# A matrix exponential from the square of the skew matrix: twelve product rounds instead of fourteen, in an 8-core conditioned transformer block

## The chip, the cores and the metric

The kernel runs on all 8 cores of one Trainium2 chip. The two sequences of 1024 tokens are cut into 8 pieces of 256 tokens, one for each core; four cores share a sequence, and each computes what it needs of the whole sequence by itself. The cores exchange nothing. The metric is the device time of one execution in microseconds (us), which the slowest of the 8 cores sets.

## The reference, cut to what matters

```python
def _rotation(cond, W, b):
    v = silu(cond) @ W.T + b                     # 2016 angles
    A = zeros((2, 64, 64)); A[upper] = v; A[lower] = -v
    return expm(A)                               # a 64 x 64 rotation for each sequence
U, _ = qr(P)                                     # P is 288 x 64
R = _rotation(cond, W, b)
z = einsum('btn,nd->btd', x, U)
x = x + einsum('btd,nd->btn', z @ R - z, U)      # tokens rotated in the plane of U
...
xn = ln(x) * (1 + sc_msa) + sh_msa               # then one transformer block of width 288:
qkv = xn @ w_qkv + b_qkv                         # attention with 16 heads, layer norms
...                                              # of q and k, and an MLP of width 1152
```

The change is in how `expm(A)` is computed. Only `expm(A) - I` is needed, since `z @ R - z` is.

## The kernel before, in words

Every engine has its program in one function, and waits on semaphores written out by hand; nothing is scheduled automatically.

**The elimination.** The QR factor is not computed column by column over 288 rows. From P'P (64 x 64) and the top of P the kernel runs two linked eliminations, called z and m, in 8 blocks of 8 steps. A block's 8 steps are small VectorE (DVE) instructions on 64 partitions, with a square root and a scaled row on ScalarE (ACT) beside them (L712, L717). Between blocks there is a trip through TensorE (PE): `update_z` (L1072) turns the block's rows, DVE copies them out (`keep_z_rows`, L1706 to L1708), PE subtracts the product (L1086, L1087), and `rep_z` (L1061) spreads the next block's square back to all partitions. `update_m` and `rep_m` do the same for m, four slots later. PE takes its instructions in the order of the program, so whatever stands ahead of `update_z` in it has to be done first. When all blocks are done DVE writes W_sb (L1826), PE multiplies it with the exponential in three steps (L1348, L1352, L1355), and DVE keeps the result as KT_two (L1831); the tokens' rotation (`rotate`, L1360) starts from that.

**What PE does beside it.** The loop at L1327 goes over the 8 blocks. In each, `beside_elimination(b)` (L1300) does some other work first. `short_parts` (L1275) is a queue of single matmuls: angles, coordinates, the basis times the weights, and then the *input passes* (L1193, recorded at L1208 and L1211), 126 matmuls of 288 columns that make 18 tiles of q, k and v. `gap(n)` (L1290) takes the next n from that queue, so the numbers in `GAPS` (L70) and `ROUND_GAPS` (L73) say how many matmuls stand between two steps of the other work. What is left of the 126 passes at the end is done by `fill` in the stage after the elimination (L1349, L1353, L1356, L1449, L1465, L1468). `keep_clock` (L1295) issues matmuls of the identity with no other use.

**The exponential.** The angles come from PE, go through the DMA queue and become the skew matrix S, scaled by 2**-8 (`keep_skew`, L849, keeps S and -S side by side). It takes 14 *rounds*. A round is a group of fp32 matmuls of 64 x 64 blocks on PE (`expm_round`, L1247) and one ACT instruction that copies the result out of PSUM (`keep_x`, L854). Each round works on a pair of 64 x 64 matrices, one the transpose of the other. Rounds 0 to 5 are Horner steps of the degree-six polynomial, one degree a round; rounds 6 to 13 square the result 8 times as 2X + XX, which keeps the identity out. A round of 0 to 4 or 6 to 12 is one *wide* matmul (64 x 64 by 64 x 128, with a multiple of the identity on one side, L1263 or L1261) and two *narrow* ones (64 x 64 by 64 x 64, L1267). Every fp32 matmul is recorded as two instructions. Round 5 has the two narrow ones alone; round 13 needs one half of the pair (L1256, L1257).

The rounds are spread over blocks 4 to 7 of the elimination by hand. `EXPM_BLOCKS` (L71) says which rounds stand in `beside_elimination` of blocks 4 to 7, each followed by `ROUND_GAPS[b - 4]` matmuls of the queue. `EXPM_TRIPS` (L72) names the one round between `rep_z` and `update_m` of blocks 4, 5 and 6. So the order is 0, 1, [2], 3, 4, 5, [6], 7, 8, 9, [10], 11, 12, 13, with the trips' rounds in brackets. `EXPM_SLOTS` (L64) says at which slot of ACT's own program each `keep_x` stands; ten slots belong to a block, so slots 60 to 69 are block 6. ACT also evacuates the input passes (`keep_a0`, slots in `A0_SLOTS`, L84). The multiples of the identity are made once by GpSimd (POOL) at the start of the kernel (L482, L483).

Of the kernel before, what the change touches and what calls it, by code (L numbers as in the profile page):

```python
# [15 lines left out]
ALU = mybir.AluOpType  # L16
# [5 lines left out]
D = 64  # L22
# [27 lines left out]
NEWTON_STEPS = 2 + 3 * NEWTONS  # L50
SCORE_BOUND = 60.0
SCALE = 64.0
SQUARINGS, TAYLOR = 8, 6
ROUNDS = SQUARINGS + TAYLOR
BLK = 8
BLOCKS = D // BLK
CYCLE = BLK + 3
# [3 lines left out]
CHAIN_SLOTS = CYCLE * BLOCKS + M_LAG  # L61
WEIGHT_SLOTS = (33, 34, 35, 36, 37, 39, 41, 48, 49, 52)

EXPM_SLOTS = (46, 47, 50, 55, 56, 57, 60, 65, 66, 67, 70, 75, 76, 77)  # L64
ROW_LOADS = 16 * 8
RESID_X2, RESID_STATS = 2, 4
TURNED_ROWS, TURNED_NORM = QT, 2 * QT
ROW_STEPS, ROW_SHIFTED, ROW_TURNED = 5, 2, 3

GAPS = ((0, 0, 0, 0, 0, 0), (0, 1, 1, 3, 1, 1), (0, 1, 1, 3, 1, 1), (3, 1, 1, 3, 1, 1), (0, 2, 2, 2, 2, 2)) + ((0, 2, 2, 3, 2, 2),) * 3  # L70
EXPM_BLOCKS = (range(0, 2), range(3, 6), range(7, 10), range(11, ROUNDS))  # L71
EXPM_TRIPS = (2, 6, 10)  # L72
ROUND_GAPS = (3, 5, 5, 8)  # L73


CHAIN_IDLE = ((7, 0, 1, 5, 3, 1, 2), (4, 14, 2, 1, 3, 1, 3), (4, 10, 0, 1, 3, 0, 0), (0, 10, 0, 4, 0, 0, 1)) + ((0, 0, 0, 0, 0, 0, 0),) * 4
# [15 lines left out]
def build(nc, x_own, x_t, cond_t, P, P_t, W_fold, b_fold, w_mod, b_mod_cols, b_mod, w_qkv, b_qkv, g_q, g_k,  # L92
          w_proj, b_proj, w1, b1_cols, w2, b2, out):
    with ExitStack() as ctx:
        def sb(name, shape, dt=F32):
            return ctx.enter_context(nc.sbuf_tensor(name, shape, dt))

        def sem(name):
            return ctx.enter_context(nc.semaphore(name))

        ps = ctx.enter_context(nc.psum_tensor("ps", [P128, 8, 512], F32))
# [4 lines left out]
        eye = ident[0:D, 0:D]  # L106
# [6 lines left out]
        neg_half = sb("neg_half", [P128, 16])  # L113
        minus_cols = sb("minus_cols", [P128, 3])
        sign_x, weight_signs, neg_scale = sb("sign_x", [P128, 1]), sb("weight_signs", [P128, 1]), sb("neg_scale", [P128, 3])
        scaled_i = sb("scaled_i", [D, 5, D])
        flip = sb("flip", [D, D])
        neg_i = sb("neg_i", [32, 32])
        fold_up, fold_low = sb("fold_up", [32, D]), sb("fold_low", [32, D])
# [3 lines left out]
        def cut(arena, at, *shape, dt=F32, rows=P128):  # L123
            n = int(np.prod(shape)) // (1 if dt == F32 else 2)
            view = arena[0:rows, at:at + n]
            if dt != F32:
                view = view.bitcast(dt)
            if len(shape) == 1:
                return view
            names = "abcd"[:len(shape)]  # L130
            return view.rearrange(f"p ({' '.join(names)}) -> p {' '.join(names)}", **dict(zip(names, shape)))
# [121 lines left out]
        lowT, neg_lowT = sb("lowT", [D, D]), sb("neg_lowT", [D, 32])  # L253
        a_expm = sb("a_expm", [P128, GROUPS * P128])
        skew, X, E = cut(a_expm, 0, 2, D, rows=D), cut(a_expm, 2 * D, 2, 2, D, rows=D), cut(a_expm, 6 * D, D, rows=D)
        turn_by = cut(a_expm, 0, GROUPS, P128)

        Z, AT = ps[0:D, 0, 0:D], ps[0:D, 0, D:2 * D]
# [21 lines left out]
        vparts_ready, lowT_ready, skew_psum, skew_ready, xp_psum = sem("vparts_ready"), sem("lowT_ready"), sem("skew_psum"), sem("skew_ready"), sem("xp_psum")  # L280
        xp_kept, g_step, k_psum, k_kept, zk_psum = sem("xp_kept"), sem("g_step"), sem("k_psum"), sem("k_kept"), sem("zk_psum")
# [151 lines left out]
        def _(pool):  # L433
            n_const = 0

            def step(ins):
                nonlocal n_const
                n_const += 1
                ins.then_inc(const_step, 1)
                pool.wait_ge(const_step, n_const)  # L440
# [38 lines left out]
            for m, sign in ((fold_up, 1), (fold_low, -1)):  # L479
                step(pool.memset(m[:, :], 1.0))  # L480
                step(select(m[:, :], ALU.is_gt, 0.0, 0, [[sign, D]], -sign))
            for j in range(5):  # L482
                step(pool.tensor_scalar(scaled_i[:, j, :], eye, float(j + 2), None, ALU.mult))  # L483
            pool.memset(lowT[:, :], 0.0).then_inc(const_ready, 1)
            step(pool.memset(ident16[:, :], 0.0))
            select(ident16[:, :], ALU.not_equal, 1.0, 0, [[-1, P128]], 1).then_inc(const_ready, 1)
# [203 lines left out]
        def _(act):  # L690
# [34 lines left out]
            def copy(to, src, signal, scale=1.0):  # L725
                act.activation(to, src, ACT.Copy, scale=scale).then_inc(signal, 1)  # L726
# [125 lines left out]
                    act.activation(skew[:, m, :], ps[0:D, 3, 0:D], ACT.Copy, scale=sign * 2.0 ** -SQUARINGS).then_inc(skew_ready, 1)  # L852

            def keep_x(n):  # L854
                j = TAYLOR - n
                act.wait_ge(xp_psum, n + 1)
                if n == ROUNDS - 1:
                    copy(E[:, :], ps[0:D, 3, 0:D], xp_kept)
                else:
                    copy(X[:, n % 2, :, :], ps[0:D, 3, 0:2 * D].rearrange("p (m j) -> p m j", m=2), xp_kept,  # L860
                         1.0 / j if j > 1 else 1.0)

            def scale_w1(c, high):
                rows = P128 if c < 2 else REM3
# [29 lines left out]
            def beside_elimination(slot):  # L894
# [43 lines left out]
                if slot in WEIGHT_SLOTS:  # L938
# [5 lines left out]
                    else:  # L944
                        scale_w2(n - 7)
                if slot in EXPM_SLOTS:
                    keep_x(EXPM_SLOTS.index(slot))
                for n, at in enumerate(A0_SLOTS):
# [85 lines left out]
            last = slice(P128, 2 * P128)  # L1034
            for c in range(3):
                rows = P128 if c < 2 else REM3
# [14 lines left out]
        def _(pe):  # L1051
# [194 lines left out]

            def expm_round(n):  # L1247

                j = TAYLOR - n
                if n == 0:  # L1250
                    pe.wait_ge(skew_ready, 2)
                else:
                    pe.wait_ge(xp_kept, n)
                if n == ROUNDS - 1:
                    old = X[:, (n - 1) % 2, :, :]
                    pe.matmul(ps[0:D, 3, 0:D], scaled_i[:, 0, :], old[:, 0, :], start=True, stop=False, skip_group_check=True)  # L1256
                    pe.matmul(ps[0:D, 3, 0:D], old[:, 1, :], old[:, 0, :], start=False, stop=True, skip_group_check=True).then_inc(xp_psum, 1)  # L1257
                    return
                both = ps[0:D, 3, 0:2 * D].rearrange("p (m j) -> p m j", m=2)
                if n >= TAYLOR:  # L1260
                    pe.matmul(both, scaled_i[:, 0, :], X[:, (n - 1) % 2, :, :], start=True, stop=False, skip_group_check=True)  # L1261
                elif j > 1:
                    pe.matmul(both, scaled_i[:, j - 2, :], eye.unsqueeze(1).broadcast_to([D, 2, D]), start=True, stop=False, skip_group_check=True)  # L1263
                for m in range(2):
                    old = eye if n == 0 else X[:, (n - 1) % 2, m, :]
                    left = skew[:, m ^ 1, :] if j >= 1 else X[:, (n - 1) % 2, m ^ 1, :]
                    mm = pe.matmul(ps[0:D, 3, D * m:D * m + D], left, old, start=(j == 1 and m == 0), stop=True, skip_group_check=True)  # L1267
                mm.then_inc(xp_psum, 1)

            def input_passes(n):  # L1270
# [19 lines left out]
            def gap(n):  # L1290

                for _ in range(n):
                    next(short)
# [6 lines left out]
            def beside_elimination(b):  # L1300
# [11 lines left out]
                else:  # L1312
                    if b == 4:
# [4 lines left out]
                        gap(1)  # L1318
                    for n in EXPM_BLOCKS[b - 4]:
                        expm_round(n)  # L1320
                        gap(ROUND_GAPS[b - 4])
                    if b == 6:
# [4 lines left out]
            for b in range(BLOCKS):  # L1327
# [5 lines left out]
                if b + 1 < BLOCKS:  # L1333
# [4 lines left out]
                    if b >= 4:  # L1338
                        expm_round(EXPM_TRIPS[b - 4])
                    gap(gaps[3])  # L1340
# [9 lines left out]
            pe.wait_ge(k_kept, 1)  # L1350
            pe.wait_ge(xp_kept, ROUNDS)
            pe.matmul(ps[0:D, 2, D:2 * D], E[:, :], WT[:, :], start=True, stop=True).then_inc(k_psum, 1)  # L1352
# [17 lines left out]
            def tile(t):  # L1370
                return slice(P128 * t, P128 * t + P128)
# [166 lines left out]
            for half in range(2):  # L1538
                pe.wait_ge(oacc_ready, half + 1)
                for j in range(QT):  # L1540
                    for g in (2 * half, 2 * half + 1):
                        mm = pe.matmul(ps[:, j, P128 * g:P128 * g + P128], o_acc[:, g, tile(j)], turn_by[:, g, :], start=True, stop=True)  # L1542
# [40 lines left out]
            for j in range(QT):  # L1583
                for m in range(FF):
                    if j == 0:
                        pe.wait_ge(hid_step, 2 * m + 2)
                    for i, (h, w) in enumerate(((hid_h, w2_h), (hid_h, w2_l), (hid_l, w2_h))):
                        mm = pe.matmul(ps[:, 6 + j, 0:H], h[:, m, tile(j)], w[:, m, :], start=(m == i == 0), stop=(m == FF - 1 and i == 2))  # L1588
# [585 lines left out]
```

## Time and profile before

| | |
|---|---|
| time, median of 3 runs | 236.46 us (234.92, 236.46, 237.31) |
| time of the profiled execution | 236.36 us |
| its span on the slowest core (core 4) | 234.5 us |
| spans of the 8 cores | 229.8 to 234.5 us |
| busy on core 4: PE, DVE, ACT, POOL | 202.5, 154.4, 131.3, 68.6 us |
| instructions | 4831 |

The span runs from the first to the last instruction of a core; the time also holds what lies around it, 1.86 us here. The profile is of core 4 unless a row says otherwise. The clock given for PE is the share of full speed that it was granted: 1.00 is 2.4 GHz, 0.50 is 1.2 GHz. PE busy times are modelled ends of pipelined matmuls. In the chain of waits each row is a start, a length and what the chain went through in it; in the timeline each row is a start, a duration, the engine, the line, the operation, output and input, and in brackets the idle time before it with what ended it.

### The profile page before, as it was taken

To read this page: it belongs to the slowest core of one execution; us is meant where nothing else is said; L and a number is where in the kernel's file an instruction comes from. 1 tells how busy PE (TensorE), PEld (TensorE's weight loads), DVE (VectorE), ACT (ScalarE), POOL (GpSimd) and SP (SyncE) were. 2 spreads that over 40 slices of the span, in tenths; PEclk is the share of its full clock that TensorE was granted. 3 is DMA by queue.
4 is the path that set the end of the run, shared out by engine and by line. 5 is a ranking of instruction groups with operands and counts; after the bars stand their busy time and mean duration, and the time that the engine had idled before them with its cause. 6 is when DMAs were issued, how large, how long until landed. Compare 5 with 4: busy or idle time off the path is not lost.

```text
span 234.5 us, 4831 instructions; the slowest of 8 cores (229.8 to 234.5 us)
## 1 busy us (share of the span) xinstructions
PE 202.5 (86%) x1521; PEld 127.9 (55%) x1521; DVE 154.4 (66%) x799; ACT 131.3 (56%) x364; POOL 68.6 (29%) x159
## 2 busy tenths in 40 slices
PE   1909999999984998899999997979989996796894
PEld 1805869766561553456666554645334331785783
DVE  0793695569897757568778639799887512278662
ACT  2731573399999539834445325683768887013420
POOL 2770065000079704130101103234444661014000
PEclk9985555899997555555555598599999999589999
DMA  1999999989397789730002000000000000000001
GB/s 23 188 243 312 207 231 263 193 67 260 79 268 56 27 62 115 85 39 4 1 0 19 3 0 0 1 0 3 3 0 4 0 6 4 6 0 0 3 0 52
DMA packets 9125, 16.57 MB, mean 71 GB/s; under 512 B 2110, under 2 KB 6887, under 8 KB 8808
## 3 DMA queue, kind: packets, MB, share of 16 engines
q1 hardware_dynamic: 7592, 13.48, 28.2%
q0 software_dynamic: 1504, 2.73, 9.8%
q8 instruction: 14, 0.23, 0.4%
q14 instruction: 15, 0.12, 0.2%
HBM read 12.43 MB, written 0.29 MB: 54 GB/s over the span
## 4 chain that ended last, share of the span: by engine, by line
PE 54%; ACT 16%; DVE 11%; issue 9%; DMA 6%; SPq 1%; POOL 1%; POOLq 0%; ACTq 0%; DVEq 0%
PE ps L1208 9%; PE ps L1298 7%; DMA a_mod<-in_w_mod 6%; PE ps L1442 4%; PE ps L1588 3%; PE ps L1109 3%; PE ps L1580 3%; PE ps L1428 2%; PE ps L1267 2%; ACT a_prob L1013 2%; DVE a L1864 2%; PE ps L1211 2%; PE ps L1542 2%; PE ps L1261 2%; PE ps L1368 1%
## 5 line engine op out<-in xcount | busy, mean ns | idle before, releaser
L1298 PE MATMUL ps<-ident 128*128 128x128 f32 x230 | 41.2, 336 | 0.0
L1298 PEld LDWEIGHTS ps<-ident 128*128 128x128 f32 x230 | 35.9, 239 | 4.8 <-issue 4.1
L1013 ACT ACTIVATE a_prob<-ps 128x1024 f32<-128x1024 f32 x32 | 31.4, 1027 | 10.2 <-PE ps L1428 10.2
L1208 PE MATMUL ps<-a_wh,a_x 128*128 128x288 f16 x72 | 24.4, 409 | 0.0
L1442 PE MATMUL ps<-a_prob,a_x 128*32 128x256 f32 x256 | 20.2, 391 | 1.0 <-POOL a_x L649 0.8
L726 ACT ACTIVATE a<-ps 128x288 f32<-128x288 f32 (+7 forms) x28 | 10.4, 387 | 14.2 <-PE ps L1551 7.9
L722 ACT ACTIVATE r_rows<-z_blk,inv_root 64x9 f32<-64x9 f32 (+3 forms) x64 | 18.3, 287 | 0.0
L715 ACT ACTIVATE inv_root<-z_rcp 64x1 f32<-64x1 f32 x64 | 12.5, 195 | 10.1 <-DVE z_rcp L1625 9.7
L1644 DVE SCALAR_TENSOR_TENSOR z_blk<-z_prod,z_rcp,z_blk 64x63 f32<-64x63 f32 (+6 forms) x56 | 14.8, 265 | 0.9
L1208 PE MATMUL ps<-a_wh,a_prob 128*128 128x288 f16 x36 | 14.8, 410 | 0.0
L1428 PE MATMUL ps<-a_mod 64*128 64x256 f16 x128 | 13.7, 273 | 0.8 <-DVE a_mod L1936 0.6
L1697 DVE SCALAR_TENSOR_TENSOR m_blk<-m_prod,m_rcp,m_blk 64x64 f32<-64x64 f32 (+6 forms) x56 | 13.9, 248 | 0.4
L1654 DVE SCALAR_TENSOR_TENSOR m_pos<-m_blk 64x9 f32<-64x9 f32 (+7 forms) x63 | 10.1, 161 | 4.1 <-ACT m_blk L710 3.0
L1667 DVE SCALAR_TENSOR_TENSOR w_rows<-m_pos,m_rest 64x9 f32<-64x9 f32 (+7 forms) x63 | 10.8, 172 | 2.2
L1634 DVE TENSOR_TENSOR z_prod<-z_blk 64x63 f32<-64x63 f32 (+6 forms) x56 | 10.9, 194 | 1.9 <-ACT z_blk L701 1.9
L1708 DVE COPY z_rows<-ps 8x192 f32<-8x192 f32 x7 | 2.4, 344 | 14.1 <-PE ps L1081 14.1
L1208 PEld LDWEIGHTS ps<-a_wh,a_x 128*128 128x128 f16 x72 | 8.4, 124 | 5.2 <-issue 1.2
L1109 PE MATMUL ps<-a_mod,silu 96*32 96x288 f32 x36 | 6.2, 687 | 5.4 <-DMA a_mod<-in_w_mod 5.4
L1625 DVE RECIPROCAL z_rcp<-z_blk 64x1 f32<-64x1 f32 x64 | 9.7, 152 | 1.1
L1681 DVE TENSOR_TENSOR m_prod<-m_blk,w_rows 64x64 f32<-64x64 f32 (+6 forms) x56 | 10.4, 186 | 0.0
L1673 DVE RECIPROCAL m_rcp<-w_rows 64x1 f32<-64x1 f32 x63 | 9.6, 152 | 1.1
L544 POOL TENSOR_TENSOR inv_sq<-inv_root 64x8 f32<-64x8 f32 x8 | 3.1, 387 | 24.0 <-ACT inv_root L715 23.9
(331 smaller groups left out, 476.9 us busy)
## 6 DMA issues: line engine op xcount, KB each, us to landing
a_prob<-in_W_fold SPq DMA_DIRECT2D x1, 2304.0 KB, 26.8
a_mod<-in_w_mod SPq DMA_DIRECT2D x1, 1944.0 KB, 13.2
a_prob<-in_w SPq DMA_DIRECT2D x1, 1296.0 KB, 6.5
a_x<-in_x_own SPq DMA_DIRECT2D x1, 1152.0 KB, 31.9
a_mod<-in_w SPq DMA_DIRECT2D x1, 1152.0 KB, 14.3
a_x<-in_x_t SPq DMA_DIRECT2D x1, 1024.0 KB, 15.2
a_w<-in_w_qkv SPq DMA_DIRECT2D x1, 864.0 KB
a_w<-a_prob POOLq DMA_DIRECT2D x3, 216.0 KB, 6.1
```

Of the source, the lines that this page charges most:

```text
L715: act.activation(inv_root[:, s:s + 1], z_rcp[:, s:s + 1], ACT.Sqrt).then_inc(z_root, 1)
L722: act.activation(r_rows[:, b % 2, k, k:BLK + 1], z_blk[:, b % Z_SLOTS, k, k:BLK + 1], ACT.Copy, scale=inv_root[:, s:s + 1]).then_inc(r_row ...
L1013: act.activation(prob[:, n % SLOTS, :], ps[:, slot:slot + 2, :].rearrange("p a q -> p (a q)"), ACT.Exp, scale=HD ** -0.5).then_inc(exp_don ...
L1109: mm = pe.matmul(ps[32 * g:32 * g + 32, bank, 0:H], silu[:, k, :], w_mod_sb[:, k, H * blk:H * blk + H], start=(k == 0), stop=(k == NC - 1) ...
L1208: pe.matmul(to, xs[:, c, tokens], w[:, c, cols], start=(pas == 0), stop=False)
L1298: pe.matmul(ps[:, bank, 0:P128], ident[:, :], ident[:, :], start=True, stop=True)
L1428: mm = pe.matmul(ps[:, 2 * (n % 2) + e, OWN * h:OWN * h + OWN], k_op[rows, 2 * u + h, tile(t)], q_op[rows, 2 * u + h, :], start=True, stop ...
L1442: mm = pe.matmul(ps[32 * h:32 * h + 32, 4 + u // 2, OWN * (u % 2):OWN * (u % 2) + OWN], v_op[:, t, HG * u + h, :], prob[:, n % SLOTS, at:a ...
L1634: dve.tensor_tensor(z_prod[:, 0:n, 0:n + 2], blk[:, k + 1:BLK, k:k + 1].broadcast_to([D, n, n + 2]), blk[:, k:k + 1, k + 1:BLK + 2].broadc ...
L1644: dve.scalar_tensor_tensor(out=rest, in0=z_prod[:, 0:n, 0:n + 2], scalar=z_rcp[:, s:s + 1], in1=rest, op0=ALU.mult, op1=ALU.subtract, reve ...
L1667: dve.scalar_tensor_tensor(out=w_rows[:, k, k:BLK + 1], in0=m_pos[:, k:BLK + 1], scalar=2.0, in1=m_rest[:, k:BLK + 1], op0=ALU.mult, op1=A ...
L1697: dve.scalar_tensor_tensor(out=rest, in0=m_prod[:, 0:n, 0:n], scalar=m_rcp[:, s:s + 1], in1=rest, op0=ALU.mult, op1=ALU.subtract, reverse1 ...
```

## The change

The polynomial is evaluated from S squared, in four rounds: round 0 makes SS (one narrow matmul, half a pair, kept as `skew_sq`); round 1 makes I/24 + S/120 + SS/720 as three wide matmuls; round 2 makes I/2 + S/6 + SS X as three wide ones; round 3 makes S + SS X as two wide ones. Since the same left operand serves both halves of the pair, the product with SS is one wide matmul where the Horner step had two narrow ones. Rounds 4 to 11 are the eight squarings, as before: one wide and two narrow, and the last one half of the pair.

POOL makes six multiples of the identity, not five. `keep_x` no longer scales. The order becomes 0, 1, [2], 3, 4, 5, [6], 7, 8, [9], 10, 11: block 6 has two rounds in `beside_elimination` where it had three, and block 7 two where it had three. In block 6 each is followed by 7 matmuls of the queue, not 5 (14 in all, not 15); in block 7 by 12, not 8 (24 in all, as before).

```diff
-SQUARINGS, TAYLOR = 8, 6
-ROUNDS = SQUARINGS + TAYLOR
+SQUARINGS, POLYNOMIAL = 8, 4
+ROUNDS = SQUARINGS + POLYNOMIAL
+FRACTIONS = (2, 1 / 2, 1 / 6, 1 / 24, 1 / 120, 1 / 720)
+TWICE, HALF_I, SIXTH, BY_24, BY_120, BY_720 = range(6)
...
-EXPM_SLOTS = (46, 47, 50, 55, 56, 57, 60, 65, 66, 67, 70, 75, 76, 77)
+EXPM_SLOTS = (46, 47, 50, 55, 56, 57, 60, 65, 66, 70, 75, 76)
...
-EXPM_BLOCKS = (range(0, 2), range(3, 6), range(7, 10), range(11, ROUNDS))
-EXPM_TRIPS = (2, 6, 10)
-ROUND_GAPS = (3, 5, 5, 8)
+EXPM_BLOCKS = (range(0, 2), range(3, 6), range(7, 9), range(10, ROUNDS))
+EXPM_TRIPS = (2, 6, 9)
+ROUND_GAPS = (3, 5, 7, 12)
...
+        skew_sq = cut(a_expm, 7 * D, D, rows=D)
...
-            for j in range(5):
-                step(pool.tensor_scalar(scaled_i[:, j, :], eye, float(j + 2), None, ALU.mult))
+            for j, f in enumerate(FRACTIONS):
+                step(pool.tensor_scalar(scaled_i[:, j, :], eye, f, None, ALU.mult))
...
             def keep_x(n):
-                j = TAYLOR - n
                 act.wait_ge(xp_psum, n + 1)
-                if n == ROUNDS - 1:
+                if n == 0:
+                    copy(skew_sq[:, :], ps[0:D, 3, 0:D], xp_kept)
+                elif n == ROUNDS - 1:
                     copy(E[:, :], ps[0:D, 3, 0:D], xp_kept)
                 else:
-                    copy(X[:, n % 2, :, :], ps[0:D, 3, 0:2 * D].rearrange("p (m j) -> p m j", m=2), xp_kept,
-                         1.0 / j if j > 1 else 1.0)
+                    copy(X[:, n % 2, :, :], ps[0:D, 3, 0:2 * D].rearrange("p (m j) -> p m j", m=2), xp_kept)
...
+                both = ps[0:D, 3, 0:2 * D].rearrange("p (m j) -> p m j", m=2)
+                units = eye.unsqueeze(1).broadcast_to([D, 2, D])
+                old = X[:, (n - 1) % 2, :, :]
+
+                def add(left, right, first=False, last=False):
+                    return pe.matmul(both, left, right, start=first, stop=last, skip_group_check=True)
+
                 if n == 0:
                     pe.wait_ge(skew_ready, 2)
+                    mm = pe.matmul(ps[0:D, 3, 0:D], skew[:, 1, :], skew[:, 0, :], start=True, stop=True, skip_group_check=True)
                 else:
                     pe.wait_ge(xp_kept, n)
...
+                if n == 1:
+                    add(scaled_i[:, BY_24, :], units, first=True)
+                    add(scaled_i[:, BY_120, :], skew[:, :, :])
+                    mm = add(scaled_i[:, BY_720, :], skew_sq[:, :].unsqueeze(1).broadcast_to([D, 2, D]), last=True)
+                elif n == 2:
+                    add(scaled_i[:, HALF_I, :], units, first=True)
+                    add(scaled_i[:, SIXTH, :], skew[:, :, :])
+                    mm = add(skew_sq[:, :], old, last=True)
+                elif n == 3:
+                    add(eye, skew[:, :, :], first=True)
+                    mm = add(skew_sq[:, :], old, last=True)
...
+                elif n >= POLYNOMIAL:
+                    add(scaled_i[:, TWICE, :], old, first=True)
+                    for m in range(2):
+                        mm = pe.matmul(ps[0:D, 3, D * m:D * m + D], old[:, m ^ 1, :], old[:, m, :], start=False, stop=True, skip_group_check=True)
                 mm.then_inc(xp_psum, 1)
```

## Rows read from the trace of the kernel before

**Rows 1.** The cores: span and mean granted clock of each.

```profile
core 0: 229.8 us, clock 0.806
...
core 2: 233.9 us, clock 0.825
...
core 4: 234.5 us, clock 0.780
```

**Rows 2.** Core 4 by stretch: length, busy PE, PEld, DVE, ACT, POOL; clock; DMA.

```profile
116.00:118.00 2.00, 2.00 (x13) 1.34 (x12) 0.09 (x2) 0.75 (x3) 0.00 (x0) 0.50 0.01 4
...
134.00:136.00 2.00, 2.00 (x14) 1.12 (x13) 0.43 (x2) 0.41 (x1) 0.00 (x0) 0.82 0.04 8
```

**Rows 3.** Timeline of DVE on core 4: block 6's trip, and the elimination's end.

```profile
118.58 0.35 DVE L1708 COPY z_rows<-ps 8x192 f32<-8x192 f32 x1 [2.49 <-PE ps L1081]
...
132.64 0.22 DVE L1826 SCALAR_TENSOR_TENSOR W_sb<-W_plus,signs 64x64 f32<-64x64 f32 x1
...
136.36 0.28 DVE L1831 COPY KT_two<-ps 64x128 f32<-64x128 f32 x1 [0.76 <-PE ps L1355]
```

**Rows 4.** Chain of waits, core 4, block 6: rounds 7 and 8 and the passes.

```profile
110.70 0.43 PE ps L1261 x2
111.12 0.43 PE ps L1267 x4
111.55 1.31 PE ps L1208 x5
112.86 0.61 PE ps L1261 x2
113.48 0.43 PE ps L1267 x4
...
114.26 0.96 PE ps L1208 x4
```

**Rows 5.** Chain of waits, core 4: where round 0 begins, and round 5.

```profile
82.24 0.62 PE ps L1263 x2
...
101.56 0.62 PE ps L1267 x4
```

**Rows 6.** Timeline of PE on core 4, block 4: the wait after round 2.

```profile
92.06 0.38 PE L1092 MATMUL ps<-ident,w_rows 64*8 64x64 f32 x2 [0.78 <-DVE w_rows L1667]
```

**Rows 7.** Chain of waits, core 4: round 13, and the first product with W_sb.

```profile
130.95 0.41 PE ps L1256 x2
131.35 0.21 PE ps L1257 x2
...
133.60 0.40 PE ps L1348 x2
```

**Rows 8.** Timeline of DVE on core 2: the elimination's end and KT_two.

```profile
133.25 0.22 DVE L1826 SCALAR_TENSOR_TENSOR W_sb<-W_plus,signs 64x64 f32<-64x64 f32 x1
...
135.93 0.28 DVE L1831 COPY KT_two<-ps 64x128 f32<-64x128 f32 x1 [0.76 <-PE ps L1355]
```

**Rows 9.** Core 2 by stretch, columns as in rows 2: the end of block 7.

```profile
132.00:134.00 2.00, 2.00 (x13) 1.18 (x12) 1.28 (x10) 1.11 (x4) 0.00 (x0) 0.75 0.00 0
```

**Rows 10.** Chain of waits, core 4: the last fill of input passes.

```profile
148.56 1.55 PE ps L1208 x6
```

**Rows 11.** Timeline of core 4 at the start: POOL's multiples, and PE behind a DMA.

```profile
9.79 2.18 POOL L483 TENSOR_SCALAR scaled_i<-ident 64x64 f32<-64x64 f32 x5
...
17.64 3.11 PE L1109 MATMUL ps<-a_mod,silu 96*32 96x288 f32 x24 [5.36 <-DMA a_mod<-in_w_mod]
```

**Rows 12.** Core 0 by stretch, columns as in rows 2: blocks 6 and 7.

```profile
114.00:116.00 2.00, 1.82 (x16) 1.05 (x15) 0.58 (x5) 0.75 (x3) 0.00 (x0) 1.00 0.01 4
...
120.00:122.00 2.00, 1.79 (x10) 1.30 (x11) 1.53 (x10) 1.96 (x13) 0.86 (x1) 0.55 0.19 13
...
128.00:130.00 2.00, 1.31 (x11) 0.61 (x9) 1.43 (x10) 0.98 (x4) 0.00 (x0) 1.00 0.00 0
```

**Rows 13.** Timeline of DVE on core 0: the trip of block 6.

```profile
115.72 0.35 DVE L1708 COPY z_rows<-ps 8x192 f32<-8x192 f32 x1 [1.39 <-PE ps L1081]
```

More of the change, by code:

```diff
@@ L115, in build @@
         sign_x, weight_signs, neg_scale = sb("sign_x", [P128, 1]), sb("weight_signs", [P128, 1]), sb("neg_scale", [P128, 3])
-        scaled_i = sb("scaled_i", [D, 5, D])
+        scaled_i = sb("scaled_i", [D, len(FRACTIONS), D])
         flip = sb("flip", [D, D])
@@ L1247, in expm_round @@
             def expm_round(n):
-                j = TAYLOR - n
+                both = ps[0:D, 3, 0:2 * D].rearrange("p (m j) -> p m j", m=2)
[3 more added lines that the diff above has]
+                    return pe.matmul(both, left, right, start=first, stop=last, skip_group_check=True)
                 if n == 0:
                     pe.wait_ge(skew_ready, 2)
+                    mm = pe.matmul(ps[0:D, 3, 0:D], skew[:, 1, :], skew[:, 0, :], start=True, stop=True, skip_group_check=True)
@@ L1252, in expm_round @@
                 else:
                     pe.wait_ge(xp_kept, n)
[L1254 to L1267, printed above, removed]
+                if n == 1:
[9 more added lines that the diff above has]
+                    mm = add(skew_sq[:, :], old, last=True)
+                elif n == ROUNDS - 1:
+                    pe.matmul(ps[0:D, 3, 0:D], scaled_i[:, TWICE, :], old[:, 0, :], start=True, stop=False, skip_group_check=True)
+                    mm = pe.matmul(ps[0:D, 3, 0:D], old[:, 1, :], old[:, 0, :], start=False, stop=True, skip_group_check=True)
+                elif n >= POLYNOMIAL:
+                    add(scaled_i[:, TWICE, :], old, first=True)
+                    for m in range(2):
+                        mm = pe.matmul(ps[0:D, 3, D * m:D * m + D], old[:, m ^ 1, :], old[:, m, :], start=False, stop=True, skip_group_check=True)
```

## The prediction, made before the changed kernel was run

> **What bounds the kernel now.** I read the cores first, then core 4 by stretch, then DVE's timeline through the elimination, and last the chain of waits in the same place. The cores have nothing to exchange and differ by 4.7 us, 229.8 on core 0 to 234.5 on core 4 [rows 1]. The table by stretch shows PE busy for all of block 6 at a granted clock of 0.50, that is 1.2 GHz, while DVE, which carries the elimination, does nearly nothing for 2 us at the end of the block [rows 2]. DVE's timeline says why: at the trip of block 6 it waited 2.49 us for PE to turn its rows [rows 3]. So in this stage the elimination waits for whatever stands ahead of `update_z` in PE's program, and the chain of waits runs through exactly that: rounds and input passes, one after the other [rows 4]. A product removed there is time removed, as long as that wait is not used up. At the end it is different: W_sb was done at 132.86 and its first product stands at 133.60 in the chain [rows 3, 7], so there PE was late by some 0.7 us and no more.
>
> The Trainium skill says in "Trainium Kernel Development and Optimization", section "Performance Expectations", that matmul busy time is a bad metric for how close a kernel is to its roofline, because matmuls are pipelined. By that rule a full PE column could hide an engine with room to spare, and taking rounds out would return nothing, which is the second rival below. The rows lean the other way here: passes follow at 0.24 us, which is 288 columns at 1.2 GHz, and DVE's wait is an independent witness.
>
> **Prices at 1.2 GHz** [rows 4]. A wide product 0.43; two narrow ones together 0.43, so one wide costs what two narrow do and widening alone saves nothing. A pass 0.96 / 4 = 0.24. A round costs 0.61 - 0.43 = 0.18 more when it follows a pass, and the first pass after a round 1.31 - 5 x 0.24 = 0.11 more. A full round between passes is therefore 0.61 + 0.43 + 0.11 = 1.15.
>
> **Block 4.** Round 0 was 0.62 + 0.43 [rows 5]; it becomes one narrow product, 0.21 + 0.18 = about 0.40: -0.65. Round 1 gets three wide products where it had the worth of two: +0.43. Together -0.22 ahead of the pass that ACT's `keep_pw(0)` waits for, and ACT's work through block 5 hangs on that, so I let -0.22 pass on. Round 2 also gets +0.43, but PE idled 0.78 for DVE a little later [rows 6], which hides it; without that cover it would cost 0.43.
>
> **Block 5.** Round 3 is two wide products for a wide and two narrow: nothing. Round 5 was only two narrow products, 0.62 [rows 5]; now it is a squaring with a wide one on top: +0.43. Block 6 starts 0.21 late.
>
> **Block 6.** One round of three goes, 1.15, and one pass of fifteen, 0.24: -1.39. Net at the trip -1.18. DVE's wait there falls from 2.49 to 1.10, so PE still decides and the whole -1.18 reaches the elimination. With 7 passes between rounds, round 8 ends later against DVE than before; ACT's `keep_x(8)` waits for it and holds the square roots behind it by some 0.7 us. Their rows are used four slots later by m, and DVE still has 1.10 us to spare, so this costs nothing.
>
> **Block 7.** DVE needs 132.64 - 118.58 = 14.06 us from the trip to W_sb [rows 3] and nothing in that changes: W_sb at 131.46, done 131.68. PE has two rounds for three, -1.15, with the same 24 passes, and would reach the first product at 133.60 - 1.18 - 1.15 = 131.27. So PE is no longer late: `w_ready` is what ends last, and the first product moves to about 131.75, -1.85. The last round, 0.41 + 0.21 [rows 7], stays, and E is kept long before. Twelve passes in a row need `keep_a0` in time: each tile's evacuation stands at a slot that ACT reaches before PE wants the bank again, by my count of passes and slots, at 1.2 GHz; at 2.4 GHz PE may wait some tenths there, which it has.
>
> **The clock.** On core 4 PE got 2.4 GHz only inside 134 to 136 us [rows 2], after the three rounds were over; core 2 got it a little before its W_sb [rows 9]. From W_sb to KT_two core 4 took 136.36 - 132.64 = 3.72 us [rows 3], core 2 135.93 - 133.25 = 2.68 [rows 8]: 1.04 for the clock. What PE did before the rise was always a dense run of passes with at most one round in it. The new block 7 has 12 passes, a short round and 12 passes ahead of W_sb, denser than anything before, so I expect every core at 2.4 GHz by then. Core 4's KT_two would be at 131.46 + 2.68 = 134.14, -2.22; core 2's at 135.93 - 1.18 = 134.75, -1.18.
>
> **What comes back.** The pass that left block 6 is done in the last fill, which is on the chain at 1.2 GHz [rows 10]: +0.24. POOL's sixth multiple is 2.18 / 5 = 0.44 us more at the start, in front of PE's 5.36 us wait for a DMA [rows 11]: hidden; uncovered it would be +0.44. Two ACT copies less are off the chain.
>
> **The sum.** Core 4: 234.5 - 2.22 + 0.24 = 232.5. Core 2: 233.9 - 1.18 + 0.24 = 233.0, now the slowest. With the 1.86 us around the span (236.36 - 234.5) that is 234.8, against 236.36 for the profiled execution, which lies 0.1 under the median of the runs. So -1.5 us, 0.7%. The gain on core 4 is larger than the gain in time, because another core takes its place.
>
> **Rivals.**
>
> *The clock comes already in block 6.* Core 0 had 1.00 at 114 us [rows 12], after rounds with five passes on either side, and its wait at the trip was 1.39 instead of 2.49 [rows 13]: 1.10 less. With seven passes on either side more cores should get it. If the slowest ones do, the time is 234.8 - 1.1 = 233.7. Against it: with five, the other seven cores missed it.
>
> *PE only looks full.* If something else sets the trip, the rounds come out of slack: 236.4. The 2.49 speaks against it.
>
> *Work goes, clock stays.* Cores like core 4 still reach W_sb at 1.2 GHz: 234.5 - 1.85 + 0.24 on core 4, core 2 without its 2.4 GHz 233.0 + 1.04 = 234.0: 235.9 at most.
>
> *The emptied PE loses the clock (slower).* PE now stands idle before W_sb, 0.4 us at 1.2 GHz and longer at 2.4. Core 0's clock fell to 0.55 at 120 us, after a stretch that left PE partly idle [rows 12]. If that happens ahead of the three products on the slowest cores, they pay 1.04 there, and the 8 passes and 8 products of 288 columns after KT_two run at 0.24 rather than half of that, 16 x 0.12 = 1.9: 234.8 + 2.9 = 237.7. It decides from the point where the idle costs more clock than the 1.5 us won. Against it: core 0 idled before its own W_sb, 1.31 us busy in 2, and kept 1.00 [rows 12].
>
> **How the numbers follow.** Forecast 0.50 (own range 233.9 to 235.7), clock in block 6 0.20, work alone 0.13, slack 0.09, clock lost 0.08. The runs before spread over 2.4 us by such clocks, and the median after will carry some of that, so the range goes from 233.1, a little under the first rival, to 236.5, just past the slack: about 0.1 is left above and 0.1 below. About 1% (2.4 us) is what a measurement of this kernel tells from no change: below 234.0 lies most of the first rival and a third of the forecast, 0.32; above 238.8 a part of the last rival, 0.05; the rest, 0.63, between.
>
> **What would show it.** Right: DVE's wait at block 6's trip near 1.1 us; PE idle before L1348 with W_sb 14.06 after the trip; 1.00 granted before W_sb on all cores; W_sb to KT_two near 2.7 everywhere; rounds 1 and 2 of three wide products at 0.43 each. Wrong: a trip wait near 2.5 (PE did not shrink), one near 0 with DVE or ACT setting the trip, ACT holding DVE's m rows behind `keep_x(8)` or `keep_x(11)`, PE waiting for `keep_a0` among the twelve passes, or cores at 0.50 after W_sb.

## The result, and the profile after

| | before | after |
|---|---|---|
| time, median | 236.36 us (4 executions, 234.92 to 237.31) | 233.19 us (4 executions, 232.23 to 237.47) |
| ratio, 95% interval | | 0.9853 [0.9804, 0.9903] |
| profiled execution, its span | 236.36, 234.5 us (core 4) | 232.86, 231.1 us (core 1) |
| spans of the 8 cores | 229.8 to 234.5 us | 227.6 to 231.1 us |

The time fell by 3.2 us where 1.5 was forecast: on the forecast's side, but twice its size, just inside the lower end of the range (233.1 us) and below the forecast's own range (233.9 to 235.7). Two more sets of executions of the same kernel gave ratios of 0.9881 and 0.9982, so the size is itself a question, and it is taken up with the experiments. The ratios with intervals leave out executions in a slower state (12 of 25 of the kernel after, nine of them among the 12 that are counted below, and 5 of 62 before), while what is said to be "of all executions" leaves out nothing; f_idle against the kernel after is 0.993 of all and 0.998 [0.994, 1.002] without the slower ones, so what it wins is not shown outside of them.

The cores of the kernel after (span, mean granted clock), against [rows 1]:

```profile
core 1: 231.1 us, clock 0.801
core 2: 230.1 us, clock 0.852
...
core 4: 229.6 us, clock 0.814
```

On the mean of the eight the spans are 2.6 us shorter; core 4, the slowest before, is now 1.5 us below the slowest. DVE's timeline on core 1, with the trips of blocks 4, 5 and 6 and the end of the elimination, answers to [rows 3]:

```profile
86.65 0.35 DVE L1722 COPY z_rows<-ps 8x192 f32<-8x192 f32 x1 [2.24 <-PE ps L1084]
...
103.96 0.35 DVE L1722 COPY z_rows<-ps 8x192 f32<-8x192 f32 x1 [2.07 <-PE ps L1084]
...
116.86 0.35 DVE L1722 COPY z_rows<-ps 8x192 f32<-8x192 f32 x1 [1.07 <-PE ps L1084]
...
130.95 0.22 DVE L1840 SCALAR_TENSOR_TENSOR W_sb<-W_plus,signs 64x64 f32<-64x64 f32 x1
...
133.53 0.28 DVE L1845 COPY KT_two<-ps 64x128 f32<-64x128 f32 x1 [0.76 <-PE ps L1369]
```

DVE's wait at block 6's trip is 1.07 us where it was 2.49; W_sb follows 14.09 us after the trip, and KT_two 2.58 us after W_sb. The same core in the table by stretch (length, busy PE, PEld, DVE, ACT, POOL, clock, DMA share, GB/s) and PE's timeline at W_sb's first product, against [rows 2, 7, 9]:

```profile
126.00:128.00 2.00, 2.00 (x13) 1.11 (x11) 1.80 (x14) 0.38 (x2) 0.00 (x0) 0.68 0.00 0
128.00:130.00 2.00, 1.34 (x10) 0.70 (x8) 1.73 (x13) 1.30 (x6) 0.97 (x5) 1.00 0.00 0
130.00:132.00 2.00, 0.78 (x7) 0.60 (x7) 1.21 (x8) 0.00 (x0) 0.00 (x0) 1.00 0.00 0
```

```profile
128.93 0.29 PE L1214 MATMUL ps<-a_wh,a_x 99*128 99x288 f16 x1
129.06 0.29 PE L1211 MATMUL ps<-a_wh,a_x 128*128 128x288 f16 x1
131.22 0.32 PE L1362 MATMUL ps<-ident,W_sb 64*64 64x64 f32 x2 [1.88 <-DVE W_sb L1840]
```

The clock rises from 0.50 (1.2 GHz) to 1.00 (2.4 GHz) before W_sb, so the last passes run in half the time, and PE then stands idle for 1.88 us, until W_sb. The prediction had sized that bracket at 0.4 us.

The chain of waits on core 1 through block 6 goes through PE as before [rows 4], with the same prices:

```profile
110.39 0.43 PE ps L1257 x2
110.81 0.43 PE ps L1281 x4
111.24 1.31 PE ps L1211 x5
...
113.03 0.61 PE ps L1257 x2
113.65 0.43 PE ps L1281 x4
114.07 1.31 PE ps L1211 x5
```

Where the time went is best read as the mean of each stage over the eight cores of one profiled execution. The stages are cut at the start of DVE's copies of z_rows in the trips of blocks 4, 5 and 6 (z4, z5, z6), at W_sb, at KT_two, and at PE's first 128-column matmul of a_w after it (L1416 before, L1430 after). "Idle" is PE's idle time just before W_sb's first product.

| us, mean of 8 cores | start to z4 | z4 to z5 | z5 to z6 | wait at z6 | z6 to W_sb | idle | W_sb to KT_two | KT_two to a_w | rest |
|---|---|---|---|---|---|---|---|---|---|
| before | 86.56 | 16.78 | 14.17 | 2.35 | 14.02 | 0.32 | 3.06 | 16.59 | 81.26 |
| after | 85.92 | 17.37 | 12.64 | 0.88 | 13.87 | 1.93 | 2.58 | 16.65 | 80.79 |
| after, second set | 85.53 | 17.09 | 12.62 | 0.97 | 13.97 | 1.82 | 2.76 | 17.11 | 80.87 |
| after, third set | 85.09 | 17.16 | 12.78 | 1.05 | 14.09 | 1.77 | 2.76 | 17.26 | 80.79 |

### The profile page after: what moved, and what is told of

Same layout as the page of the kernel before. It is cut to its first block, busy times and chain, and to the rows that moved or that the text cites. A ratio compares the mean times of both kernels' runs of the same rounds, so it can differ in the third digit from the quotient of the medians.

```text
span 231.1 us, 4798 instructions; the slowest of 8 cores (227.6 to 231.1 us)
## 1 busy us (share of the span) xinstructions
PE 197.7 (86%) x1505; PEld 124.6 (54%) x1505; DVE 154.3 (67%) x799; ACT 131.0 (57%) x362; POOL 69.0 (30%) x160
## 4 chain that ended last, share of the span: by engine, by line
PE 46%; DVE 14%; ACT 11%; SPq 10%; DMA 8%; issue 8%; POOL 1%; POOLq 0%; ACTq 0%; DVEq 0%
PE ps L1211 8%; PE ps L1312 7%; DMA a_mod<-in_w_mod 5%; SPq L418 5%; PE ps L1456 4%; DMA a_x<-a 3%; PE ps L1602 3%; PE ps L1112 3%; PE ps L1594 3%; PE ps L1442 2%; PE ps L1430 2%; ACT a_prob L1016 2%; DVE a L1878 2%; PE ps L1214 2%; SPq L414 2%
## 5 line engine op out<-in xcount | busy, mean ns | idle before, releaser
L1211 PE MATMUL ps<-a_wh,a_x 128*128 128x288 f16 x72 | 23.5, 395 | 0.0
L1211 PE MATMUL ps<-a_wh,a_prob 128*128 128x288 f16 x36 | 14.3, 396 | 0.0
L1681 DVE SCALAR_TENSOR_TENSOR w_rows<-m_pos,m_rest 64x9 f32<-64x9 f32 (+7 forms) x63 | 10.1, 160 | 2.2
L1675 DVE TENSOR_TENSOR m_rest<-r_rows,m_blk 64x9 f32<-64x9 f32 (+7 forms) x63 | 10.1, 160 | 0.3 <-ACT r_rows L725 0.3
```

Of the source, the lines that this page charges most:

```text
L1211: pe.matmul(to, xs[:, c, tokens], w[:, c, cols], start=(pas == 0), stop=False)
```

## The experiments

The first theory: the gain is PE's time ahead of the trip of block 6, plus the clock that the denser block 7 brings before W_sb. The rivals: it is the shorter chain of rounds by itself, or the wide form of the products.

**Spare rounds.** A round of constants that nothing uses gives PE the removed round's work back, without lengthening the exponential.

```diff
-ROUND_GAPS = (3, 5, 7, 12)
+ROUND_GAPS = (3, 5, 5, 12)
...
+            def spare_round(kept):
+                pe.wait_ge(pw_kept, kept)
+                spare = ps[0:D, 5, 2 * D:4 * D].rearrange("p (m j) -> p m j", m=2)
+                pe.matmul(spare, scaled_i[:, TWICE, :], scaled_i[:, 0:2, :], start=True, stop=False, skip_group_check=True)
+                for m in range(2):
+                    pe.matmul(ps[0:D, 5, D * (m + 2):D * (m + 3)], scaled_i[:, HALF_I, :], scaled_i[:, m, :], start=False, stop=True, skip_group_check=True)
...
+                        if n == 8:
+                            spare_round(2)
+                            gap(ROUND_GAPS[b - 4])
```

The run a_block6 is this; b_block7 has the spare round after round 10 instead, with gaps (3, 5, 7, 8) and round 11 kept one slot later; c_both has both.

> The changed kernel with block 6 as PE had it before: a spare round of constants (one wide and two narrow products into a bank that nobody reads) after round 8, and 5 passes after each, 15 in all. No copy on ACT and no wait on data is put back, only PE's time. PE-time theory: the trip of block 6 waits 2.46 us for PE again on cores at 1.2 GHz (1.07 in the changed kernel), it comes 1.39 us later, W_sb to KT_two stays at 2.6 us on all cores; time about 234.4 us, ratio to the kernel before 0.992. Chain theory (the gain is two copies and two waits fewer in the row of rounds): trip wait as in the changed kernel, 233.2 us.

> The changed kernel with block 7 as PE had it before: a spare round of constants after round 10, and 8 passes after each of the three, the last copy of the exponential one slot later on ACT. Clock theory: the trip of block 6 waits 1.07 us as in the changed kernel, W_sb comes 14.05 us after the trip; but on 2 to 4 of the 8 cores PE gets 2.4 GHz only after W_sb, and those need 3.7 us from W_sb to KT_two instead of 2.6; time about 234.0 us, ratio 0.990. If the clock plays no part: 2.6 us on all cores, 233.2 us, since DVE sets W_sb.

> Both blocks as PE had them before: spare rounds after round 8 and after round 10, passes 5, 5, 5 and 8, 8, 8. What is left of the change are the cheaper rounds 0 to 5 and two ACT copies less. If PE's time and the clock are the whole gain: 235.8 to 236.6 us, ratio 0.998 to 1.002. If something else in the change gives part of it (the start, the stage of the scores), the time stays below 235.2.

Measured: a_block6 0.9912 [0.9865, 0.996], b_block7 0.9873 [0.9832, 0.9915], c_both 0.9977 [0.9921, 1.0033]. DVE's timeline on core 1 of a_block6, at block 6's trip:

```profile
118.72 0.35 DVE L1732 COPY z_rows<-ps 8x192 f32<-8x192 f32 x1 [2.49 <-PE ps L1084]
```

The wait is back at 2.49 us, to the hundredth, on a kernel whose exponential still has twelve rounds (2.39 to 2.49 on six of its cores; the other two had the clock early). So the trip's gain is PE's time and not the chain of rounds. In b_block7 the wait stays at 1.07 us on six of the cores. Core 0 by stretch, W_sb being at 128.44 and KT_two 3.67 us later:

```profile
128.00:130.00 2.00, 2.00 (x10) 1.07 (x9) 0.75 (x4) 0.50 (x2) 0.00 (x0) 0.50 0.00 0
130.00:132.00 2.00, 2.00 (x14) 1.13 (x13) 0.27 (x2) 0.41 (x1) 0.00 (x0) 0.89 0.00 0
```

That was one core of eight, where two to four were expected. On the mean W_sb to KT_two is 2.74 us, inside the 2.58 to 2.76 of the kernel after, and the ratio is that of the kernel after too: the second round alone has no effect that these runs can tell from none. With both rounds back the time is that of before.

**The wide form alone.** d_narrow writes the products with the square as two narrow matmuls, as the squarings have them:

```diff
+                def halves(left, rights):
+                    for m in range(2):
+                        ins = pe.matmul(ps[0:D, 3, D * m:D * m + D], left, rights[m], start=False, stop=True, skip_group_check=True)
+                    return ins
...
-                    mm = add(skew_sq[:, :], old, last=True)
+                    mm = halves(skew_sq[:, :], (old[:, 0, :], old[:, 1, :]))
```

> The changed kernel with the three products with the square (in rounds 1, 2 and 3) as two narrow matmuls each, not one wide. One wide at 0.43 us costs what two narrow do, so: the same as the changed kernel, 233.2 us, within 0.3%. If the wide form itself saves: up to 3 times 0.4 us, less what hides in block 4, some 234.0 us.

Measured: 0.9872 [0.9818, 0.9925], which is the kernel after's. z4 to z5 is 17.23 us on the mean (after: 17.09 to 17.37 in three sets). PE's timeline of round 2 on its core 1 has two wide products and then the narrow pair:

```profile
87.20 0.63 PE L1257 MATMUL ps<-ident,scaled_i 64*64 64x128 f32 x2
87.62 0.63 PE L1257 MATMUL ps<-a_expm,scaled_i 64*64 64x128 f32 x2
88.05 0.63 PE L1261 MATMUL ps<-a_expm 64*64 64x64 f32 x4
88.61 0.90 PE L1188 MATMUL ps<-a_wh,pc_h 128*128 128x432 f16 x2
```

The pair begins 0.43 us after the wide product before it, and what follows it begins 0.56 us after the pair; in the kernel after, where the third product is wide, these are 0.43 and 0.56 as well (89.40 and 89.96 us on core 1). The widening itself saves nothing that shows.

**The same work, denser.** e_dense is the kernel before with only the passes of block 7 moved:

```diff
-                        gap(ROUND_GAPS[b - 4])
+                        gap(ROUND_GAPS[b - 4] if b < 7 else (12, 10, 2)[n - 11])
```

> The kernel before, with the 24 passes of block 7 in gaps of 12, 10 and 2 behind rounds 11, 12 and 13 where it had 8, 8 and 8: no product and no pass is taken out, only the dense runs come earlier. Theory (the clock part of the gain is won by the denser run of passes ahead of W_sb): the wait at block 6's trip stays at 2.49 us, z_rows of block 5 to z_rows of block 6 stays at 14.3 us, but W_sb to KT_two is 2.6 to 2.8 us on all or nearly all cores and the time is 0.3 to 1.0 us below before, ratio 0.996 to 0.999. Rival (it is the rounds taken out of block 7 that let the clock rise, not the order of the passes): two to four cores at 3.7 us as before, ratio 1.000.

Measured: 0.995 [0.9922, 0.9979]; mean W_sb to KT_two 2.80 us for 3.06, the wait at the trip still 2.3 to 2.5 on seven cores. So 0.5% is to be had from the order of the passes, with no product taken out. It did not make all cores fast (three at 3.06 to 3.13 us), and the ratio is a little better than expected.

**Passes moved on.** If PE's queue sets the trips and PE idles ahead of W_sb, passes should move from blocks 5 and 6 into block 7. y1_gaps moves four out of block 6, y2_gaps also seven out of block 5; slots of ACT's evacuations move along. The first added line is y1_gaps, the second y2_gaps.

```diff
-ROUND_GAPS = (3, 5, 7, 12)
+ROUND_GAPS = ((3, 3), (5, 5, 5), (5, 5), (12, 16))
...
+ROUND_GAPS = ((3, 3), (3, 3, 2), (5, 5), (14, 21))
```

> The kernel after, with four passes moved out of block 6 into block 7: 5 and 5 passes behind rounds 7 and 8, 12 and 16 behind rounds 10 and 11. Theory (the wait at the trip is PE's queue and nothing else, and PE has 1.9 us to spare ahead of W_sb in the kernel after): four passes of 0.24 us take the trip's wait from 1.07 us to about 0.1 on the cores at 1.2 GHz, z_rows of block 5 to z_rows of block 6 from 12.9 to 11.9 us, W_sb follows in 14 us as before; 0.9 us below the kernel after, ratio to before 0.980 to 0.985. Rival (the slowest core of each execution is set by start, tail and clock, and the trip no longer decides): same as the kernel after, 0.985 to 0.987.

> As the run before it, and block 5's gaps 3, 3 and 2 passes where they were 5, 5 and 5, block 7's 14 and 21: seven more passes out of block 5 into block 7. Theory: the trip's wait of block 5 (1.9 to 2.2 us in the kernel after) goes to about 0.5 and the late DMA in front of a pass of block 5 (up to 2.3 us of waiting PE on four cores) no longer stands in front of round 4; another 1.5 us below the run before, ratio 0.973 to 0.980. Rival: with so many passes behind round 11 PE reaches W_sb's first product late on cores whose clock has not risen (21 passes at 0.24 us are 5.0 us), or the DVE chain of m holds the elimination instead; then 0.980 to 0.987 and a wait for PE in front of KT_two.

> The changed kernel as it is, once more, on the same chip as the three above. Theory (the ratio found is the change's and not one execution's luck): ratio 0.985 to 0.989 in five rounds, spans' mean 229.5 to 230.2, the trip's wait 1.07 on six or more cores, W_sb to KT_two at most 2.8 on at least six. Rival (about half of the gain over the forecast was luck of the profiled execution and of three rounds): 0.990 to 0.994.

Measured: y1_gaps 0.9879 [0.9821, 0.9936], y2_gaps 0.9852 [0.9813, 0.989], after_again 0.9881 [0.9834, 0.9928]. y1_gaps missed: the trip's wait went to nothing and z5 to z6 to 11.95 us as expected, the median core came to 229.1 us (after_again: 229.65), and the time did not follow: 235.11 us, median of all executions. In each of y1_gaps and after_again the profile shows one core that lost what the others gained: core 5 took 20.59 us from KT_two to a_w and core 6 20.90, where the median core took some 17. That led to the second theory.

**The second theory: some cores give the clock away again.** f_idle fills PE's idle stretch with seven matmuls of the identity that nothing uses; after_third is the kernel after on the same chip.

```diff
-CHAIN_IDLE = ((7, 0, 1, 5, 3, 1, 2), (4, 14, 2, 1, 3, 1, 3), (4, 10, 0, 1, 3, 0, 0), (0, 10, 0, 4, 0, 0, 1)) + ((0, 0, 0, 0, 0, 0, 0),) * 4
-IDLE_BANKS = (5, 5, 5, 7) + (3,) * 4
+CHAIN_IDLE = ((7, 0, 1, 5, 3, 1, 2), (4, 14, 2, 1, 3, 1, 3), (4, 10, 0, 1, 3, 0, 0), (0, 10, 0, 4, 0, 0, 1)) + ((0, 0, 0, 0, 0, 0, 0),) * 3 + ((0, 7, 0, 0, 0, 0, 0),)
+IDLE_BANKS = (5, 5, 5, 7) + (3,) * 3 + (5,)
```

> The kernel after, with seven matmuls of the identity (some 0.2 us each at 2.4 GHz) behind the passes of block 7, where PE stood idle 1.7 to 1.9 us ahead of W_sb's first product; no result uses them. In the last two runs of other kernels one core each (spans 233.6 and 233.5 us) had its clock rise at 124 to 126 us, fall again at 129 to 130 us behind that idle stretch, and then took 20.6 to 20.9 us from KT_two to the turning of the tokens where its neighbours took 16 to 17. Theory (the emptied PE gives the clock away again on some cores in some executions, and this stretches the tail of the times): with the idle stretch filled no core falls back between 126 and 134 us, cores of 233 us and more go from one in eight of all executions to under one in twenty, the mean over the cores stays at 229.7 to 230.4, and the median of all executions comes to 232.5 to 233.5. Rival (those cores fall for a reason that does not lie in this kernel): one in eight as before, and the median of all executions at 233.2 to 235.4.

> The changed kernel as it is, on the same chip as the run before it, for the comparison with it. Theory: mean over cores and executions 229.7 to 230.4, one core in eight at 233 us or more, the median of all executions 233.2 to 235.4. Rival: no core at 233 or more in most executions, median 232.5 to 233.3, and what was seen on the second chip was that chip's.

> The version with the passes moved from blocks 5 and 6 into block 7, once more, on the same chip as the two above. Theory (35 passes in block 7 leave no idle stretch ahead of W_sb, and the trips no longer wait): mean over the cores 227.7 to 228.4, no core at 233, ratio to before 0.980 to 0.986. Rival (a lucky chip): a core at 233 or more in one execution of four, ratio 0.986 to 0.990.

> The kernel after with the seven matmuls of the identity ahead of W_sb, once more and on another call's chip, since six executions are few. Theory (the idle stretch is what costs the clock): at most one execution in six has a core 4 us or more above the median core, where the kernel after had one in 12 of 25; median of all executions 232.5 to 233.8, ratio to before 0.983 to 0.990. Rival (the six were luck, or that chip's): two or three such executions in six, median of all 234.5 to 236.

Measured: f_idle 0.9868 [0.9804, 0.9932] and after_third 0.9982 [0.9933, 1.003] on one chip, y2_again 0.9798 [0.9731, 0.9864] there too; f_idle_again 0.993 [0.9899, 0.9961] on another. after_third missed: its median of all executions is 236.01 us where 233.2 to 235.4 was expected, with more of the tail than expected. What happens is plain in after_third. Its cores, and then two of them by stretch, core 6 first and core 0 after it:

```profile
core 0: 228.7 us, clock 0.813
...
core 6: 233.6 us, clock 0.781
```

```profile
124.00:126.00 2.00, 1.93 (x14) 1.17 (x12) 1.72 (x13) 1.43 (x7) 0.83 (x5) 0.86 0.00 0
126.00:128.00 2.00, 0.39 (x3) 0.30 (x4) 1.38 (x10) 0.25 (x1) 0.14 (x1) 0.99 0.00 0
128.00:130.00 2.00, 2.00 (x10) 1.03 (x9) 0.41 (x2) 0.01 (x1) 0.00 (x0) 0.50 0.00 0
...
148.00:150.00 2.00, 2.00 (x10) 1.28 (x9) 0.33 (x2) 0.73 (x3) 1.34 (x1) 0.50 0.00 0
```

```profile
126.00:128.00 2.00, 0.97 (x8) 0.53 (x6) 1.73 (x13) 0.93 (x4) 0.91 (x5) 1.00 0.00 0
128.00:130.00 2.00, 0.86 (x7) 0.59 (x7) 1.16 (x7) 0.00 (x0) 0.00 (x0) 1.00 0.00 0
130.00:132.00 2.00, 2.00 (x16) 1.19 (x14) 0.50 (x2) 0.49 (x2) 0.00 (x0) 1.00 0.00 0
```

Both cores had risen to 1.00 by 125 us and both idled ahead of W_sb. On core 6 the clock fell to 0.50 at 128 us and stayed there past 150. DVE's and PE's timelines of core 6:

```profile
127.34 0.22 DVE L1840 SCALAR_TENSOR_TENSOR W_sb<-W_plus,signs 64x64 f32<-64x64 f32 x1
...
131.35 0.28 DVE L1845 COPY KT_two<-ps 64x128 f32<-64x128 f32 x1 [1.50 <-PE ps L1369]
```

```profile
127.61 0.33 PE L1362 MATMUL ps<-ident,W_sb 64*64 64x64 f32 x2 [1.68 <-DVE W_sb L1840]
...
152.23 0.95 PE L1430 MATMUL ps<-ident,a_w 128*128 128x128 f16 x14
```

And of core 0:

```profile
128.87 0.22 DVE L1840 SCALAR_TENSOR_TENSOR W_sb<-W_plus,signs 64x64 f32<-64x64 f32 x1
...
131.45 0.28 DVE L1845 COPY KT_two<-ps 64x128 f32<-64x128 f32 x1 [0.76 <-PE ps L1369]
```

```profile
129.14 0.33 PE L1362 MATMUL ps<-ident,W_sb 64*64 64x64 f32 x2 [2.17 <-DVE W_sb L1840]
...
148.45 1.51 PE L1430 MATMUL ps<-ident,a_w 128*128 128x128 f16 x24
```

Core 6 was 1.53 us ahead at W_sb. It took 4.01 us to KT_two where core 0 took 2.58, and 20.88 us from there to a_w where core 0 took 17.00: 5.3 us lost, and with them most of the execution's gain, since the slowest core is the time. The falls of the two other profiles look alike: in after_again core 6 went to 0.50 at 128.9 us, 0.4 us behind the end of its idle stretch as in after_third, and in y1_gaps core 5 at 130.8 us, 1.9 us behind it. In f_idle the stretch is filled. PE's timeline of its core 5, and the stretch:

```profile
129.97 1.72 PE L1312 MATMUL ps<-ident 128*128 128x128 f32 x14
131.87 0.33 PE L1362 MATMUL ps<-ident,W_sb 64*64 64x64 f32 x2 [0.18 <-DVE W_sb L1840]
```

```profile
130.00:132.00 2.00, 1.82 (x18) 1.62 (x16) 1.58 (x11) 0.41 (x1) 0.31 (x2) 1.00 0.00 0
```

How often it happens is counted from the spans of all executions: those in which at least one core lies 4 us or more above the kernel's median core, which is the median of all its cores' spans in all its executions. "Idle" is the mean of the profiled executions, as above.

| kernel | idle, us | executions | with such a core | median core, us | time, median of all, us |
|---|---|---|---|---|---|
| before (four sets) | 0.32 | 62 | 8 | 231.9 | 236.13 |
| e_dense | 0.23 | 12 | 1 | 231.1 | 234.82 |
| b_block7, c_both | 0.55, 0.35 | 7, 6 | 1, 2 | 230.05, 231.25 | 233.42, 236.4 |
| after (three sets) | 1.77 to 1.93 | 25 | 12 | 229.7 | 235.36 |
| a_block6, d_narrow, y1_gaps | 1.60, 1.93, 1.41 | 6 each | 2, 2, 4 | 230.55, 229.3, 229.1 | 235.0, 234.5, 235.11 |
| f_idle (two sets) | 0.41, 0.34 | 18 | 0 | 229.85 | 234.16 |
| y2_gaps (two sets) | 0.64 | 12 | 1 | 227.75 | 231.66 |

Where PE idles 1.4 us or more, 20 of 43 executions have such a core (12 + 2 + 2 + 4); where it idles 0.64 or less, 13 of 117, so there are other ways for a core to fall behind. That most of the 20 fell in this one is inferred from the counts; the clock itself is seen in three profiles. Filling the stretch leaves the median core where it was (229.85 against 229.7) and takes the tail away: over all executions, and over all of them only, the mean time is 233.88 us for f_idle and 235.60 for the kernel after, a ratio of 0.993 [0.989, 0.996] (interval by drawing executions anew). The rival, that those cores fall for a reason outside this kernel, does not fit the counts: on one chip 6 of 12 executions of the kernel after have such a core and none of f_idle's 6, and y2_gaps, with other work in the stretch, has 1 in 12. f_idle_again still missed its number: no such core in twelve executions, as expected, but 234.25 us and 0.993 where 0.983 to 0.990 was expected. On two of its cores W_sb to KT_two was 3.10 and 3.12 us, with the clock at 1.00 only some 1.3 us before W_sb; there the passes ended late, the seven matmuls (1.72 us) came behind them, and W_sb's first product stood 0.57 and 0.58 us behind the end of W_sb instead of 0.05.

The best version is y2_gaps, which fills the stretch with passes that are needed. DVE's timeline on core 2 of y2_again at the three trips:

```profile
87.56 0.34 DVE L1722 COPY z_rows<-ps 8x192 f32<-8x192 f32 x1 [2.24 <-PE ps L1084]
...
103.56 0.34 DVE L1722 COPY z_rows<-ps 8x192 f32<-8x192 f32 x1 [0.73 <-PE ps L1084]
...
115.51 0.35 DVE L1722 COPY z_rows<-ps 8x192 f32<-8x192 f32 x1
```

Block 5's wait falls from 1.9 to 0.73 us, block 6's is gone. Its expected first ratio (0.973 to 0.980) was not reached on the first chip (0.985) and was on the second (0.980).

## Why the prediction was right and wrong, step by step

- **Blocks 4 and 5** held. DVE's wait at block 4's trip went from 2.46 to 2.24 us, the -0.22 forecast, and z4 to z5 from 16.78 to 17.16 us in the third set, +0.38 for the +0.43 forecast (17.09 in the second; 17.37 in the first profile, where four cores also waited 1.28 us or more for a DMA). On the mean the start is 0.64 us shorter, but 0.4 of that is core 7 alone, whose clock stayed at 1.00 until 79 us where core 6's fell at 69. The cover of round 2 held too: PE's 0.78 us wait for DVE [rows 6] is 0.35 on core 1, shorter by the 0.43.
- **Block 6** held: the wait at the trip 1.07 us for 1.10; from z5 to z6 12.90 us on core 1 for 14.31 on core 4 before, -1.41 for -1.39.
- **"PE only looks full"** fell: a spare round brought the 2.49 us back. The Trainium skill's "Trainium Kernel Development and Optimization", section "Performance Expectations", calls matmul busy time a bad metric for closeness to the roofline, and the prediction read from it that the rounds could come out of slack. The trace does not bear that reading out in this stage: the trip's wait answers to PE's work by the hundredth.
- **Block 7** held in its chain and failed in one term. W_sb came 14.09 us after the trip for 14.06, and `w_ready` ended last. But PE was forecast 0.4 us early and was 1.7 to 2.2 us early: the 0.4 was worked out at 1.2 GHz, and the next paragraph had the clock rise before W_sb. Only the slower rival put the two together ("longer at 2.4"), without a size.
- **The clock** rose before W_sb on all eight cores, and W_sb to KT_two was 2.58 to 2.59 us on all, for "near 2.7 everywhere"; in the second and third set one core of eight took 3.99 and 4.01. On cores 0 and 2 it came already in block 6 (trip waits 0.34 and 0.30), the first rival.
- **The last fill's +0.24** was not seen on the mean: KT_two to a_w 16.65 us for 16.59.
- **The sum was the step that failed.** It took the span of core 2 in one execution, 233.9 us, and kept the start but for -0.22, and everything behind the last fill, as they were. The core that set the time after, core 1, came out at 231.1 us and not at 233.0. In between it agrees with the sum: z4 to z5 17.31 us for 17.20, z5 to z6 12.90 for 12.93, on to W_sb 14.09 for 14.05, on to KT_two 2.58 for 2.68. The 1.9 us lie at the two ends, 1.24 in the start (block 4's trip at 86.65 us for 87.89) and 0.64 behind KT_two (97.57 us for 98.21).
    - The start's difference was there at block 3's trip (67.56 us on core 1; 68.98 on core 2 before). Ahead of that trip the change touches only POOL's multiples, and over the eight cores its mean did not move (66.92 us before, 66.96 after). Which core is late looks like chance: in the 62 executions before, each of the eight cores is the slowest at least four times. Core 2's late start could not be carried over.
    - The 0.64 has no shown cause. Leaving out the cores whose clock fell, KT_two to the end takes 97.44, 97.50 and 97.45 us on the mean in the three sets, for 97.85 before; but e_dense, with the old rounds, has 97.60.
- **Luck and size.** By the same steps the mean core should gain 1.18 + 1.04 x 3/8 - 0.24 = 1.3 us; it gained 2.6 in the first profile, and the median core 2.2 over all executions (231.9 to 229.7). So the cores gained more than forecast. The first result, with such a fallen core in one execution of four, shows that gain and more: 3.2 us. In part this was luck, as the three ratios (0.985, 0.988, 0.998) average 0.991 where 0.993 was forecast.
- **The slower rival was right in its mechanism and wrong in its place.** "The emptied PE loses the clock" was set beside the forecast as another outcome with a chance of 0.08. It is part of the same outcome: it strikes single cores (19 of 200 lie 4 us or more above the median core), in 12 of 25 executions. Its price was set at 2.9 us and measured 5.3, because the clock stayed at 0.50 for more than 20 us behind KT_two, not for 16 passes and products. The argument against it, that core 0 idled before its own W_sb and kept 1.00, is true of most cores, and not evidence for all eight.

Over all executions the change is 235.60 us against 236.16 on the mean, 0.998 [0.994, 1.001], and with the idle stretch filled 0.990 [0.988, 0.992]. The forecast, 0.993, lies between; the comparison that was predicted gave 0.985.

What stays open: which core falls. In after_third core 6 fell behind 1.68 us of idle time and core 0 kept its clock behind 2.17.

## What to carry to other kernels

Where cores don't exchange anything, the time is a maximum over them: a change that helps the median core by 2 us and costs one core in ten 5 us gives most of it back, so read the spans of all cores in all executions, not the slowest core of one profile. Time taken out of PE ahead of a wait can be lost again on single cores if PE stands idle in that wait: move needed work there, as y2_gaps did, before or together with taking work out. When one step of a forecast raises the clock, work out the next step's idle time at the raised clock. And a forecast of a maximum over cores needs the spread of their starts, not the one core that was slowest in one profile.

## What the runs showed of the hardware that was not expected

Two cores of after_third had the clock at 1.00 by 125 us and idled ahead of W_sb; the one with the shorter idle time fell to 0.50 at 128 us, the other stayed at 1.00 past 140. On four cores of the first profile after, PE waited 1.28 to 2.28 us in block 5 for a load for which it had waited 0.79 us at most before; why is not known. The row on core 1, in PE's timeline:

```profile
97.81 0.42 PE L1214 MATMUL ps<-a_wh,a_x 99*128 99x288 f16 x1 [1.28 <-DMA a_x<-a]
```
